# Selective-scan block with routed experts: PSUM channel sums evicted one slot later, and pairs of residual additions joined

## The edit

`y_out(c, 0)` ran at the end of slot 16 and now runs in slot 17, directly behind that slot's scan tile. `y_out(c - 1, 1)` ran late in slot 0 of the next chunk and now runs in slot 1, directly behind the scan tile. That of the last chunk, X = 1, stays at the head of the tail. The residual additions of two neighbouring token tiles, each of 256 columns, become one addition of 512 columns, in the slots and in the tail.

```diff
             def proj_slot(c, f, j):
-                if j == 0:
-                    y_out(f, 1)
                 if (k := proj_in(c, j)) is not None:
                     bank = proj_bank(c, k)
                     v.wait_ge(S["o"], f * U + 2 * k + 2)
-                    for u in (2 * k, 2 * k + 1):
-                        V.tensor_tensor(Rt(f, u), Rt(f, u), PS[:, bank, (u % 2) * D:(u % 2 + 1) * D], ALU.add) \
-                            .then_inc(S["x1"], 1)
+                    pair = flat(R[:, tok(f, 2 * k):tok(f, 2 * k) + 2, :])
+                    V.tensor_tensor(pair, pair, PS[:, bank, :], ALU.add).then_inc(S["x1"], 2)
                     v.wait_ge(S["x1"], f * U + 2 * k + 2)
                     for u in (2 * k, 2 * k + 1):
                         ch.inc(V.bn_stats(st[:, u, :], Rt(f, u)))
@@
             def slot(c, n, j):
                 if scanned(c):
                     scan_tile(c, j)
+                    if j == 1 and there(c - 1, 0):
+                        y_out(c - 1, 1)
+                    if j == NA + 1:
+                        y_out(c, 0)
                     if j == STEP_X1:
                         step_sum(c, 1)
@@
-                if scanned(c) and j == NA:
-                    y_out(c, 0)
@@ end_step
                 if s < U // 2:
                     v.wait_ge(S["o"], f * U + 2 * s + 2)
-                    for i in (2 * s, 2 * s + 1):
-                        V.tensor_tensor(Rt(f, i), Rt(f, i), PS[:, 7, (i % 2) * D:(i % 2 + 1) * D], ALU.add) \
-                            .then_inc(S["x1"], 1)
+                    pair = flat(R[:, tok(f, 2 * s):tok(f, 2 * s) + 2, :])
+                    V.tensor_tensor(pair, pair, PS[:, 7, :], ALU.add).then_inc(S["x1"], 2)
                     v.wait_ge(S["x1"], f * U + 2 * s + 2)
```

## The computation

```python
mod = (silu(c) @ wmod).reshape(2, 6, 1, -1)        # sa, ca, ga, sb, cb, gb
h = layernorm(x) * (1 + ca) + sa                   # x: (2, 2048, 256)
# attention stand-in: layer norm, in_proj 256 -> 96, conv of 3 taps, silu, then a selective scan
dbc = u @ x_proj_W.T                               # delta (rank 6), B and C (16 states)
delta = softplus(dbc[..., :6] @ dt_proj_W.T + dt_proj_b) * 0.001
def step(s, inp):
    s = dA_t * s + dBu_t                           # s: (batch, 96 channels, 16 states)
    return s, einsum('bdn,bn->bd', s, C_t)
y = scan(step) + u * D_param
x = x + ga * (y @ out_proj_W.T + residual)
# then the feed-forward part: one of 8 experts for each token, and a shared one
h = layernorm(x) * (1 + cb) + sb
x = x + gb * (routed(h) + shared(h))
return x
```

## The kernel as it stood

| | us |
|---|---|
| median of 3 runs (720.5 to 721.84) | 720.77 |
| the profiled execution | 720.82 |
| its span in the trace | 719.0 |
| busy: PE / DVE / ACT / POOL | 591.5 / 544.5 / 337.6 / 441.9 |
| busy from 208 to 234 us (26 us): PE / DVE / POOL | 16.7 / 20.8 / 19.2 |
| busy from 328 to 395 us (67 us): PE / DVE / POOL | 56.5 / 61.4 / 46.9 |
| DVE idle from 138 to 437 us, ended by router logits (L1269) | 15.6 |
| the same, ended by a channel sum (L1214) | 15.0 |
| the same, ended by an output projection (L1239) | 7.4 |

### Its profile

The page is one execution under the profiler, slowest core; times in us unless marked ns, Lnnn a source line. Parts: engine busy times, 40 slices in busy tenths (PEclk is TensorE's granted clock), DMA queues, the critical chain, the costliest instruction groups (busy, mean ns, idle before and its releaser), DMA issues.

```text
span 719.0 us, 11067 instructions
## 1 busy us (share of the span) xinstructions
PE 591.5 (82%) x3187; PEld 349.7 (49%) x3232; DVE 544.5 (76%) x1091; ACT 337.6 (47%) x706; POOL 441.9 (61%) x444
## 2 busy tenths in 40 slices
PE   3776668887766889977889799799779999999994
PEld 1442434343332345534445455575446666666662
DVE  5878998798877688889899986567946666666663
ACT  0448547686445666467653572354133333333330
POOL 1175786476996588987766873340067766666622
PEclk9998789999986999999999999999899999999998
DMA  7803212314656345454956459914033332222310
GB/s 219 223 1 95 85 59 88 93 58 132 205 173 191 109 147 173 136 175 151 298 171 190 157 181 346 429 75 147 29 106 101 96 82 85 72 89 88 85 33 9
DMA packets 58188, 96.75 MB, mean 135 GB/s; under 512 B 12008, under 2 KB 29683, under 8 KB 57012
## 3 DMA queue, kind: packets, MB, share of 16 engines
q1 hardware_dynamic: 49300, 80.27, 34.7%
q0 software_dynamic: 5616, 14.43, 6.9%
q10 hardware_dynamic: 3216, 1.35, 0.8%
HBM read 70.58 MB, written 26.35 MB: 135 GB/s over the span
## 4 chain that ended last, share of the span: by engine, by line
PE 53%; DVE 23%; issue 9%; ACT 6%; POOL 4%; DMA 3%; SPq 0%; DVEq 0%; POOLq 0%; ACTq 0%
PE PS L1683 9%; PE PS L1684 9%; PE PS L1682 8%; PE PS L1625 6%; DVE WR L1228 6%; DVE PS L1221 4%; PE PS L1689 3%; PE PS L1616 2%; POOL WR L595 2%; PE PS L1560 2%; PE PS L1668 2%; PE PS L1526 2%; PE PS L1578 2%; PE PS L1568 1%; PE PS L1676 1%
## 5 line engine op out<-in xcount | busy, mean ns | idle before, releaser
L595 POOL TENSOR_TENSOR WR<-WR 128x512 f32<-128x512 f32 x96 | 126.5, 1320 | 54.6 <-DVE WR L1228 51.7
L1228 DVE TENSOR_TENSOR_SCAN WR<-WR,PS 128x512 f32<-128x512 f32 x96 | 122.9, 1280 | 10.4 <-issue 5.9
L1625 PE MATMUL PS<-WR,CST 128*128 128x512 f32 x192 | 108.5, 648 | 3.1 <-POOL WR L595 3.1
L1616 PE MATMUL PS<-WR 96*128 96x512 bf16 x96 | 39.2, 410 | 61.2 <-DVE WR L1228 59.7
L848 ACT ACTIVATE WR<-H,WR 128x512 f32<-128x512 f32 x96 | 68.9, 718 | 32.2 <-DVE WR L1228 32.0
L1498 DVE TENSOR_TENSOR av<-sg,PS 128x512 f32<-128x512 f32 x39 | 26.8, 688 | 65.1 <-ACT sg L1014 65.1
L649 POOL DMA_INDIRECT H<-xs,idin x39 | 39.2, 1006 | 59.0 <-DVEq L1407 47.4
L666 POOL DMA_INDIRECT out<-yb,idout x39 | 39.6, 1016 | 49.9 <-DVE yb L1512 34.2
L1221 DVE TENSOR_TENSOR PS<-H,PS 128x512 f32<-128x512 f32 x96 | 65.8, 685 | 0.1
L1014 ACT ACTIVATE sg<-PS 128x512 f32<-128x512 f32 x39 | 23.3, 597 | 86.0 <-PE PS L1684 86.0
L1683 PE MATMUL PS<-WR,hT 128*128 x156 | 59.1, 379 | 1.9 <-DVE hT L1493 0.9
(11 more groups left out here) (258 smaller groups left out, 1520.3 us busy)
## 6 DMA issues: line engine op xcount, KB each, us to landing
WR<-crows SPq DMA_DIRECT2D x64, 192.0 KB, 3.3
WR<-wsp SPq DMA_DIRECT2D x8, 1536.0 KB, 15.6
WR<-crows SPq DMA_DIRECT2D x64, 128.0 KB, 3.3
WR<-in_L_ffn_gate_up_proj SPq DMA_DIRECT2D x32, 256.0 KB, 3.3
wsp<-yb SPq DMA_DIRECT2D x24, 256.0 KB, 2.1
wsp<-WR SPq DMA_DIRECT2D x24, 256.0 KB, 2.0
WR<-crows SPq DMA_DIRECT2D x64, 64.0 KB, 3.5
WR<-in_L_ffn_down_proj SPq DMA_DIRECT2D x16, 256.0 KB, 3.0
```

The lines of the kernel that those rows point to most:

```text
L595: nc.gpsimd.tensor_tensor(g[:, k % 2, :], hs[:, k % NH, :], cs[:, k % NCS, :], ALU.mult).then_inc(S["g"], 1)
L1228: V.tensor_tensor_scan(hs[:, k % NH, :], dA[:, k % 2, :], PS[:, i % 2, :], state[:, i:i + 1], ALU.mult, ALU.add).then_inc(S["sc"], 1)
L1616: T.matmul(PS[:, i % 2, :], sel[0:SR, i, :], parts(c, SR), start=True, stop=True) \
L1625: T.matmul(PS[:, 3, :], ident, g[:, (c * NTILE + i) % 2, :], start=(i in (0, NA)), stop=(i in (NA - 1, NTILE - 1))).then_inc(S["y"], 1)
```

## On the chip

Change in run time: -1.3%.

| | before | after |
|---|---|---|
| median, us (each of 4 runs) | 721.31 (720.5 to 722.13) | 713.44 (711.6 to 715.71) |
| the profiled execution, us | 720.82 | 713.52 |
| its span, us | 719.0 | 711.7 |
| first scan tile begins / last scan tile begins, us | 67.94 / 431.09 | 69.92 / 423.86 |
| from first to last scan tile, us | 363.15 | 353.94 |

The change is faster: the ratio of times is 0.9874 with an interval of 0.9842 to 0.9906, and the median fell by 7.9 us. In the two profiled executions the scanned part became 9.2 us shorter; the lead-in, which the change does not touch, happened to take 2.0 us more in the one of after, and the tail took the same (719.0 - 431.09 = 287.9 us and 711.7 - 423.86 = 287.8 us).

What follows compares the result with a forecast made beforehand. VectorE was taken to set the pace of most slots in the scanned chunks. The terms 8.7 - 1.2 - 2.5 + 0.9 gave about 6 us, lowered to 5 us: 715.8 us, range 711.5 to 720.3.

Steps and rivals of the forecast that it cites:

- the joined additions: Residual additions: a pair at 0.74 us becomes one operation of 512 columns at 0.685 us, 0.9 us gained in all.
- two places of the second chunk: At 171 and 226 us GpSimd and TensorE in turn hold the chunk, so about 6 us was lowered to 5 us.
- The main cause: Scanned chunks: in-order VectorE waits 12.9 us for channel sums at five evictions, holding back ready scan tiles; at most 8.7 us returns.
- The prediction's rival: At the moved places TensorE's queue is the true limit, products pushed back once per chunk: about 723 us; slower, chance 0.09.
- no wait can give back more than 1.9 us: At each moved eviction one scan tile, multiplication 0.685 us and scan 1.280 us overlapping, about 1.9 us, caps the gain.
- 1.2 us for TensorE's waits: TensorE's next sum waits 0.35 us for each moved eviction, seven times 2.5 us, perhaps half reaching VectorE: 1.2 us off.
- 2.5 us for others to move in: More of VectorE's gain turns into waits for TensorE and GpSimd, router logits already costing 15.6 us: 2.5 us off.
- The two evictions that waited for nothing: The moved evictions at 324 and 411 us wait for nothing today; no gain was counted for them.

## Looking back

### Why the time fell by 7.9 us where 5 were forecast

The prediction said that five of the moved evictions waited 12.9 us for their channel sum, that a scan tile of 1.9 us would run in each wait, which gives back 8.7 us at most, and that waits of TensorE and GpSimd would take 3.7 us of that; with 0.9 us for the joined additions it came near 6 us and settled on 5, 715.8 us, because it took two places of the second chunk to be held by GpSimd and TensorE. Measured were 713.44 us against 721.31, within its range. The parts did not all come out: the waits filled were as forecast, a gain by TensorE's clock was missing from it, and the losses that it took off were too large and in part put on the wrong engines.

**The main cause** is what it named: VectorE issues in order, and the evictions stood ahead of a scan tile whose input lay ready. With both sums moved and the additions left alone the kernel took 714.22 us, 7.8 us less than the kernel before; with the additions joined and no sum moved it took 723.75 us, no different from it. The idle time ahead of the moved evictions fell from 12.9 to 1.43 us; with 2.55 us of waits of the scan tiles put ahead of them, 4.0 us are left, so 8.9 us of waiting were filled, where the sum had 8.7. All idle time of VectorE in the scanned part fell by 10.0 us and its busy time rose by 0.8. By chunk the scanned part won 0.7, 5.8, 1.5 and 1.2 us, 9.2 us together. The prediction's rival, TensorE's queue as the true limit and about 723 us, did not come about.

**How much a wait gives back** is at most the VectorE work put into it. With only the multiplication ahead of the moved eviction, 0.68 us, the three borders between chunks gave 0.64, 0.66 and 0.65 us; with the scan as well they gave 1.77, 1.01 and 1.01 us, where waits of 3.14, 1.59 and 1.59 us had stood. The first is near the 1.9 us of the prediction; the other two fell short of their 1.59, for a reason given below.

**The step that failed first: "no wait can give back more than 1.9 us".** At the first sum of the second chunk the time between scan tiles 16 and 20 fell by 3.75 us, and by 3.6 us with that one eviction moved alone. Of the 3.75 us 2.24 lie between tiles 16 and 18. There VectorE's idle time fell from 4.80 to 2.70 us: 1.97 us is the work put ahead, and the channel sum came 0.13 us sooner. The other 1.51 us, between tiles 18 and 20, are TensorE's clock. Before, TensorE stood idle for 2.77 us while VectorE took the sum out and ran the next tile, and its next broadcast took 0.61 us; after, it stood idle for 0.71 us and the same broadcast took 0.38 us. These are stretches of before and of after around the place, the granted clock in the third column from the end:

```profile
225.00:229.00 4.00, 1.75 (x5) 0.67 (x2) 2.17 (x3) 3.71 (x8) 3.71 (x4) 0.87 0.57 197
229.00:233.00 4.00, 3.26 (x6) 1.40 (x8) 3.93 (x6) 0.88 (x3) 1.30 (x2) 0.57 0.68 202
```

```profile
225.00:229.00 4.00, 3.29 (x12) 1.19 (x11) 3.11 (x5) 3.93 (x9) 3.71 (x5) 1.00 0.61 197
229.00:233.00 4.00, 4.00 (x13) 1.80 (x12) 3.93 (x5) 3.79 (x6) 3.13 (x3) 1.00 0.79 247
```

From 229 to 233 us the clock was 0.57 before, mostly its level of 1.2 GHz, and 1.00 after, 2.4 GHz. VectorE waited 2.04 us for the router logits behind those products before and 0.90 us after, so the clock reached it. That the idle stretch was the reason at this place is shown by the kernel before with three products added on TensorE in that idle stretch and nothing moved: its clock was 1.00 from 229 to 233 us, and the time from tile 16 to tile 20 was 1.6 us less. The stretch in that kernel:

```profile
229.00:233.00 4.00, 3.50 (x11) 1.77 (x13) 3.93 (x6) 1.77 (x4) 1.27 (x1) 1.00 0.64 213
```

The length of an idle stretch does not settle it alone: at the border before the second chunk the kernel before idled for 2.76 us and its next broadcast took 0.39 us. The Trainium skill, "TensorE: Matmul & The Clock Gate", section "HAM oscillation — how this bites in real kernels", describes a kernel whose TensorE waits for DMA transfers between groups of products and starts the next group at the low clock. The traces agree at this place, where it waits for a scan: 0.61 us for a broadcast after 2.77 us of idling, and 0.38 or 0.39 us where the stretch was filled or cut.

**The step that failed second: 1.2 us for TensorE's waits and 2.5 us for others to move in.** TensorE did wait for the moved evictions, 2.1 us in four places (0.72, 0.71, 0.34 and 0.34 us; the estimate was seven times 0.35), but nothing shows that VectorE paid for it. Its waits for router logits went from 15.6 to 14.6 us and those for the projection from 7.4 to 7.9 us. One wait that moved in was for ScalarE, which the sum did not have: at the first sum of the first chunk the scan behind the moved eviction waited 0.66 us for the decay tile that ScalarE makes. What was lost at the borders, 1.59 - 1.01 = 0.6 us each in chunks 3 and 4, was lost on VectorE itself: the step-sum addition (L1108), moved next to other work of GpSimd, grew from 0.67 to 1.37 us. The rows of VectorE and of GpSimd, before and then after:

```profile
354.51 0.67 DVE L1108 TENSOR_TENSOR H<-H,WR 128x512 f32<-128x512 f32 x1
```

```profile
352.52 1.09 POOL L632 TENSOR_TENSOR yb<-WR,yb 128x512 bf16<-128x512 f32 x1 [0.84 <-ACT yb L926]
```

```profile
346.77 1.37 DVE L1108 TENSOR_TENSOR H<-H,WR 128x512 f32<-128x512 f32 x1
```

```profile
346.50 1.09 POOL L632 TENSOR_TENSOR yb<-WR,yb 128x512 bf16<-128x512 f32 x1 [0.84 <-ACT yb L926]
```

After, GpSimd's operation runs until 347.59 us, and the addition ends 0.55 us behind it; before, it had ended at 353.61 us, 0.9 us ahead of the addition. The eight traces kept, of all kernels here, hold 64 of these additions. The 22 that began while a GpSimd operation ran took 0.82 to 1.37 us, each ending 0.55 us behind that operation; the 42 others took 0.67 to 0.69 us. The Trainium skill, "SBUF — State Buffer", section "Who interferes with whom", says that a VectorE instruction with two inputs in SBUF contends with a GpSimd instruction that reads SBUF. Both inputs of this addition lie in SBUF, and the 64 additions agree. With the moved evictions between the multiplication and the scan, the addition at these two borders began ahead of GpSimd's next operation and took 0.67 us again.

**The joined additions** were put at 0.9 us. A pair costs 0.68 us in place of 0.74, and the steps in the traces are 0.06 us where they show at all; the total with them alone had a ratio of 1.0011 (0.9985 to 1.0037). They bring nothing that can be measured.

**The two evictions that waited for nothing** cost nothing: behind the one of the last chunk the scan tiles stood where they had (7.15 us ahead on both sides of it), and at the one of the third chunk 0.6 us were even gained: a VectorE operation behind it (L1101) took 0.75 us in place of 1.40, as it began 0.81 us and not 0.15 us into a GpSimd product (L595) and in both cases ended 0.3 us behind it. At the first sum of the first chunk, which waited 1.74 us, 0.7 us were gained with the whole change and 0.9 us lost with the moves alone. The kernel with another sum moved, which is unchanged here, lost 1.3 us at the same place. The clock from tile 16 to 18 was 1.00 in the first, 0.84 in the second and 0.83 in the third, 0.98 before: what the move is worth here is hidden under steps of the clock, and why the clock was low in those two is open.

That the time came out inside the range is thus in part luck: the sum lacked the 1.5 us of the clock, and of the 3.7 us that it took off for waits less was lost, and elsewhere. Both errors made the forecast of 5 us too small.

### What to carry to other kernels

Read what an in-order engine could have run while it waited: the wait gives back the length of the ready work put ahead of it, and hardly more. Here 0.68 us of it gave 0.65 us, and 1.97 us gave 1.77 us at one border and 2.1 us of idle time in the longest wait, where the sum also ended 0.13 us sooner. Check that all inputs of that work are ready: the scan put ahead at that border waited 0.74 us for ScalarE. Then look at what the other engines did in that wait. An engine that idles behind the same operation may come back slower, as TensorE did with 0.61 us for a broadcast in place of 0.38, and a sum of durations from one engine's rows leaves that out.

### What the runs showed of the hardware that was not expected

- Three products of 128 x 256 elements that nothing reads, put into a TensorE wait of 2.77 us, made the kernel 0.3% faster (719.2 us against 721.76, ratio 0.9968, 0.995 to 0.9986): the following broadcast took 0.39 us in place of 0.61.
- A VectorE addition of 128 x 512 elements, both inputs in SBUF, took 0.67 to 0.69 us in the 42 cases in which GpSimd was not in the middle of an operation when it began, and 0.82 to 1.37 us in the 22 in which it was, ending 0.55 us behind that operation each time.
- Executions differ by 1.3 to 1.7 us at single places where their code is the same, with a granted clock of 0.83 in place of 0.98, or of 0.88 or 0.57 in place of 1.00, in the stretches read; the kernel before ranged from 720.4 to 727.07 us in 25 runs. Changes of 2 us are read more surely place by place than from totals.
